# Mixture-of-experts tail: the shared expert's down products five blocks late, and a deeper pipeline over the expert blocks with an unsplit fp32 down product

## The diff under test

1. **Shared expert.** The chunk functions become `shared_gate_up`, `shared_down` and a common order `shared_expert`: step `u` of 16 makes the gate and up products of hidden block `u`, and from `u = 5` on also the down product of tile `u - 5`; five more down products follow. `hs_h` and `hs_l` get a second buffer each, chosen by chunk. Eight weight splits remain (one after every second block), because `We_down` is no longer split. Its loads become 4 + 1 larger DMAs.
2. **Expert blocks.** Rows are turned and split two blocks ahead (`lead` 2), into four `bxT` buffers. `bhT` is one fp32 tile, copied by ACT; DVE no longer makes a remainder. The down product is a single fp32 matmul from `we_d`. DVE, no longer ACT, copies the result to `by`. There are eight `by` buffers.
3. **Row numbers.** POOL copies the last column of `bx` to `bid` (`keep_id`, four blocks ahead), and SP reloads a `bx` buffer once its block is turned and its row numbers are kept.
4. **Buffers and waits.** `yt` moves onto the weights' space. The first expert block no longer waits for the last addition to `h`; the first two hidden turns do (`sh_acc`).

```diff
-        hs_h = la("hs_h", [128, SB, SH], F32R)
-        hs_l = la("hs_l", [128, SB, SH], F32R)
+        we_d = la("we_d", [128, E * D])
+        hs_h = [la(f"hs_h{n}", [128, SB, SH], F32R) for n in range(2)]
+        hs_l = [la(f"hs_l{n}", [128, SB, SH], F32R) for n in range(2)]
...
-        by = [ba(f"by{n}", [BLK, D]) for n in range(4)]
+        bhT = [ba(f"bhT{n}", [HID, BLK]) for n in range(2)]
+        by = [ba(f"by{n}", [BLK, D]) for n in range(BX)]
+        bid = [ba(f"bid{n}", [BLK, 1], U32) for n in range(BX)]
...
-            pipeline(eng, steps, NBLK, BX, 1, 2, BX, begin)
+            pipeline(eng, steps, NBLK, BX, 2, 2, BX, begin)
+
+        def shared_expert(eng, gate_up, down, split=None):
+
+            for u in range(NU + DOWN_LAG):
+                if u < NU:
+                    gate_up(u // SB, u % SB, u)
+                    if split and u % 2 == 0:
+                        split(u // 2)
+                if u >= DOWN_LAG:
+                    down(u - DOWN_LAG)
...
             def load_block(b):
                 if b >= BX:
-                    sp.wait_ge(by_out[b % 4], 16 * ((b - BX) // 4 + 1))
+                    sp.wait_ge(b_turned, b - BX + 1)
+                    sp.wait_ge(id_kept, b - BX + 1)
...
+            def keep_id(b):
+                q = b % BX
+                pool.wait_ge(bx_in[q], 16 * (b // BX + 1))
+                need(pool, by_out[q], 16 * (b // BX))
+                G.tensor_copy(bid[q][:], bx[q][:].bitcast(U32)[:, D:ROW]).then_inc(id_kept, 1)
+
+            ID_LEAD = 4
+            for b in range(ID_LEAD):
+                keep_id(b)
             for b in range(NBLK):
+                if b + ID_LEAD < NBLK:
+                    keep_id(b + ID_LEAD)
+                q = b % BX
                 pool.wait_ge(b_ykept, b + 1)
-                pool.wait_ge(bx_in[b % BX], 16 * (b // BX + 1))
+                pool.wait_ge(id_kept, b + 1)
...
             def block_hi(b, q):
                 act.wait_ge(b_turned, b + 1)
-                need(act, b_gu, b - 1)
+                need(act, b_gu, b - 3)
...
-            blocks(act, [(1, block_hi), (0, block_silu), (-1, block_hhi), (-2, block_keep)])
+            blocks(act, [(2, block_hi), (0, block_silu), (-1, block_hT)])
...
+            def block_keep(b, q):
+                dve.wait_ge(b_y, b + 1)
+                need(dve, by_out[q], 2 * b - 2 * q)
+                V.tensor_copy(by[q][:], bank[6 + q % 2][:, 0:D]).then_inc(b_ykept, 1)
+
+            blocks(dve, [(2, block_lo), (0, block_h), (-2, block_keep)])
...
+            def shared_down(t):
+                c, tt = divmod(t, SB)
+                rows = slice(tt * TT, (tt + 1) * TT)
+                pe.wait_ge(sh_lo, SB * c + SB)
+                need(pe, sh_acc, t - 1)
...
-            pe.wait_ge(sh_acc, NT)
+            pe.wait_ge(sh_silu, NU)
+            pe.wait_ge(sh_h, NU)
...
-                product(bank[6 + par][:, 0:D], [(bhT_h[par][:], bhT_l[par][:], we_h[:, bass.ds(e, D)],
-                                                 we_l[:, bass.ds(e, D)])]).then_inc(b_y, 1)
-
-            blocks(pe, [(1, block_turn), (0, block_gu), (-1, block_hturn), (-2, block_down)], begin=expert_weights)
+                T.matmul(bank[6 + par][:, 0:D], bhT[par][:], we_d[:, bass.ds(e, D)], start=True, stop=True).then_inc(b_y, 1)
+
+            blocks(pe, [(2, block_turn), (0, block_gu), (-1, block_hturn), (-2, block_down)], begin=expert_weights)
```

More of the change, by code:

```diff
@@ L492, in _ @@
                 load_block(b)
-            for q in range(4):
-                sp.wait_ge(by_out[q], 16 * NBLK // 4)
+            for q in range(BX):
+                sp.wait_ge(by_out[q], 16 * NBLK // BX)
             for g in range(NT // YG):
@@ L1018, in _ @@
             dve.wait_ge(weights_known, 2)
[L1020 to L1040, removed]
@@ L1042, in _, with shared_gate_up @@
-            for c in range(NSH):
-                shared_chunk(c)
+            dve.wait_ge(padded, 16 * NT // 2)
+            def shared_gate_up(c, b, u):
+                dve.wait_ge(sh_silu, u + 1)
+                dve.wait_ge(sh_u, u + 1)
+                need(dve, sh_hi, u)
+                need(dve, sh_lo, u)
+                V.tensor_tensor(hs[:], sgl[:], bank[(2 * b + 1) % 4][:, 0:SH], ALU.mult).then_inc(sh_h, 1)
+                dve.wait_ge(sh_hi, u + 1)
+                need(dve, sh_y, 4 * (c - 1))
+                V.tensor_tensor(hs_l[c % 2][:, b, :], hs[:], hs_h[c % 2][:, b, :].bitcast(F32), ALU.subtract).then_inc(sh_lo, 1)
@@ L1229, in _ @@
-            for c in range(NSH):
-                shared_chunk(c)
-            pe.wait_ge(w_lo, NW)
+                for half_, (s_, free) in enumerate(((sh_g, sh_silu), (sh_u, sh_h))):
+                    need(pe, free, u - 1)
+                    cols = [slice((b * KD + k) * 2 * HID + half_ * HID, (b * KD + k) * 2 * HID + (half_ + 1) * HID) for k in range(KD)]
+                    product(bank[(2 * b + half_) % 4][:, 0:SH], [(wsh_h[:, cols[k]], wsh_l[:, cols[k]], hn2T_h[:, k, tok], hn2T_l[:, k, tok])
+                                                                 for k in range(KD)]).then_inc(s_, 1)
@@ new lines, in shared_down @@
+            def shared_down(t):
+                c, tt = divmod(t, SB)
+                rows = slice(tt * TT, (tt + 1) * TT)
+                pe.wait_ge(sh_lo, SB * c + SB)
+                need(pe, sh_acc, t - 1)
+                product(bank[4 + t % 2][0:TT, 0:D], [(hs_h[c % 2][:, b, rows], hs_l[c % 2][:, b, rows],
+                                                      wsh_h[:, SGU + b * D:SGU + (b + 1) * D], wsh_l[:, SGU + b * D:SGU + (b + 1) * D])
+                                                     for b in range(SB)]).then_inc(sh_y, 1)
@@ L1268, in block_hturn @@
                 pe.wait_ge(b_h, b + 1)
-                need(pe, b_hlo, b - 1)
+                need(pe, b_hT, b - 1)
+                if isinstance(b, int) and b < 2:
+                    pe.wait_ge(sh_acc, NT - 1 + b)
                 T.transpose(bank[4 + par][:, 0:BLK], bh[par][:], ident).then_inc(b_hturned, 1)
```

120 lines of the change are left out of this document (49 added, 71 removed).

## The computation

```python
h = patches @ W.T + b                          # 32 images x 49 tokens, D = 256
h = h + differential_attention(layernorm(h))
xt = layernorm(h).reshape(1568, 256)
scores, inds = top_k(softmax(xt @ Wg.T), 2)    # 16 experts, 2 per token; scores normalised to sum 1
y_all[t, e] = (silu(xt @ We_gate[e].T) * (xt @ We_up[e].T)) @ We_down[e].T      # hidden 128
shared = (silu(xt @ Ws_gate.T) * (xt @ Ws_up.T)) @ Ws_down.T                     # hidden 512
out = h + sum_k scores[k] * y_all[inds[k]] + sigmoid(xt @ Wsg.T) * shared
```

## Where the time went without the edit

| what | us |
|---|---|
| timed runs: median (lowest, highest) | 531.88 (524.18, 536.82) |
| profiled execution: span, core 0 | 541.3 |
| first matmul of the shared expert | 347.8 |
| first turn of an expert block (L1243) | 435.7 |
| last indirect DMA of a result block issued (L582) | 517.9 |
| end of the span | 541.3 |

### One profiled run, no edit

How to read it: one execution, slowest core, us unless ns; L and a number is a source line. 1 busy time by engine, 2 the same in 40 slices (tenths; PEclk the granted TensorE clock), 3 DMA queues, 4 the chain that set the end, 5 groups by cost and what they waited for, 6 DMA issues and landing times.

```text
span 541.3 us, 11594 instructions
## 1 busy us (share of the span) xinstructions
PE 398.8 (74%) x3554; PEld 354.9 (66%) x3555; DVE 336.6 (62%) x962; ACT 198.6 (37%) x569; POOL 149.2 (28%) x209
## 2 busy tenths in 40 slices
PE   4777768788897878878778885568686877887910
PEld 5766657677786767767667664567676877876800
DVE  2888842637677777778687775672635644444537
ACT  4433354314243334334342222330422445555600
POOL 2534441011112121212111112066740015445420
PEclk9899969958798989899998886589898999889865
DMA  7323445532615161625435010482230004343247
GB/s 249 89 72 86 158 57 103 69 57 46 118 41 115 46 119 43 101 60 91 79 53 120 9 50 0 174 345 67 74 112 14 1 20 133 93 125 112 72 126 231
DMA packets 50985, 50.48 MB, mean 93 GB/s; under 512 B 30442, under 2 KB 43502, under 8 KB 50816
## 3 DMA queue, kind: packets, MB, share of 16 engines
q1 hardware_dynamic: 46080, 38.25, 29.8%
q0 software_dynamic: 4864, 11.71, 7.0%
HBM read 23.59 MB, written 15.34 MB: 72 GB/s over the span
## 4 chain that ended last, share of the span: by engine, by line
issue 44%; PE 15%; DVE 12%; SPq 7%; POOL 6%; DMA 5%; another core or an unknown queue 5%; ACT 4%; POOLq 1%; DVEq 0%; ACTq 0%
PE bank L1081 8%; SPq L455 5%; PE pair L1081 2%; DMA Ks<-parts 2%; POOL picked L582 2%; POOL sq L535 2%; PE bank L1243 1%; DVE h L1071 1%; DMA wg_sb<-wg 1%; DMA picked<-by,bx 1%; DMA yt<-picked 1%; DVE h L1069 1%; ACT we_h L710 1%; DVE hs L1027 1%
## 5 line engine op out<-in xcount | busy, mean ns | idle before, releaser
L1167 PE MATMUL pair<-vx,PT 98*128 98x128 f32 x512 | 82.2, 311 | 32.4 <-DVE on L893 32.3
L1167 PEld LDWEIGHTS pair<-vx,PT 98*128 98x128 f32 x512 | 73.1, 220 | 37.6 <-ACT PT L668 29.8
L870 DVE TENSOR_REDUCE smax<-bank 128x8 f32<-128x392 f32 x64 | 36.0, 562 | 52.4 <-PE bank L1147 51.6
L582 POOL DMA_INDIRECT picked<-by,bx x40 | 39.3, 983 | 79.9 <-ACT by L752 63.3
L668 ACT ACTIVATE PT<-bank 98x512 f32<-98x512 f32 x64 | 38.2, 597 | 62.0 <-PE bank L1156 60.0
L535 POOL TENSOR_TENSOR sq<-att 128x256 f32<-128x256 f32 x16 | 9.7, 609 | 160.1 <-DVE att L903 160.1
L1156 PE MATMUL bank<-cs,Sm 128*98 128x128 f32 x256 | 44.6, 302 | 0.0
L576 POOL DMA_INDIRECT slots_x<-hn2x,slot_u x32 | 34.3, 1073 | 27.4 <-DVE slot_u L1001 17.9
L1092 PE MATMUL bank<-wt_h,x_h 128*98 128x256 f32 x96 | 29.9, 311 | 10.9 <-DVE wt_l L762 6.8
L1048 DVE TENSOR_TENSOR bxT_l<-bank,bxT_h 128x256 fp32r<-128x256 f32 x40 | 17.0, 425 | 30.3 <-ACT bxT_h L735 24.2
L877 DVE TENSOR_TENSOR Sm<-bank,smax 128x392 f32<-128x392 f32 x64 | 35.0, 548 | 1.2
(11 more groups left out here) (188 smaller groups left out, 1162.0 us busy)
## 6 DMA issues: line engine op xcount, KB each, us to landing
we_raw<-we SPq DMA_DIRECT2D x12, 512.0 KB, 7.3
slots_x<-pad POOLq DMA_DIRECT2D x8, 642.5 KB, 6.5
bx<-slots_x SPq DMA_DIRECT2D x40, 128.5 KB
xr<-xt SPq DMA_DIRECT2D x16, 294.0 KB, 2.8
Qs<-parts SPq DMA_DIRECT2D x96, 49.0 KB
Ks<-parts SPq DMA_DIRECT2D x96, 49.0 KB
vx<-vst SPq DMA_DIRECT2D x64, 52.1 KB
yt<-picked SPq DMA_DIRECT2D x16, 196.0 KB
```

Of the source, the lines that this page charges most:

```text
L582: G.indirect_dma_start(out=picked, out_offset=bass.IndirectOffsetOnAxis(ap=bx[b % BX][:].bitcast(U32)[:, D:ROW], axis=0), in_=by[b % 4][:] ...
L870: V.tensor_reduce(smax[b][:], s3, AX.X, ALU.max).then_inc(maxed, 1)
L1167: last = T.matmul(bank[4 + b][:, m * 2 * VN:(m + 1) * 2 * VN].rearrange("p (j n) -> p j n", j=2), PT[b][:, m, :], vx[n][:, :, h0:h0 + VN], ...
```

## On the chip

The edit saved 3.8% of the run time.

The changed kernel took 507.65 us, the median of four runs (505.48 to 509.83), against 529.38 us (524.18 to 536.82, four runs) of the kernel before on the same chip: a ratio of 0.9615 with a 95% interval of 0.9553 to 0.9678. It is faster, and the 512.0 forecast lies 4.3 us above it. A second measurement gave 504.24 (ratio 0.9542, 0.9469 to 0.9614).

A forecast was written before the change was run, and what follows sets the result against it. No engine was full in the shared expert; waits held the blocks. After the change PE was to bound the first, POOL just ahead of PE the second: -14.4 - 5.0 = -19.4 us off the median, 512 us, range 500 to 526.

The forecast's parts named there:

- Half clock ... I take two: Shared expert: of four stretches of some 3.4 us, each costing half at half clock, two were counted, adding 3.4 us.
- Late starts ... I keep 8: Shared expert: silu of chunks 1 and 2 starting some 4 us after its product was ready, adding 8 us.
- The saving of 14.4: Shared expert: down products five blocks late bring the first block turn to 421.3 against 435.7, -14.4 us.
- The base: Whole kernel: the profiled execution lay 9.4 us above the timed median; the same saving was taken off the median, giving 512.5.
- POOL's copy: Expert blocks: copying row numbers makes POOL's interval 1.80 us per block, 77.2 against 82.2, -5.0 us, POOL just bounding.
- PE as the bound of the blocks: Expert blocks: PE late next at 73.4 us (1.7 fill + 60 + 6.7 + 5), -7.5, or 74.7 to POOL's end point.
- The price of the fp32 product: Expert blocks: one fp32 down product takes 0.45 us against 0.35, +0.10 per block, making 1.50 us per block on PE.
- Waits on `by` and `bx` in the middle of groups: Expert blocks: eight result buffers and early release of bx remove both kinds of wait inside groups, 12 us.
- A: Rival, shared expert: late starts last until the scatter has drained; saving 3.7 + 5.0 = 8.7, so 523 us; chance 0.17.
- B: Rival, expert blocks: POOL clearly bounds at 2.2 us per block, +10.6; with the shared expert's gain 528 us; chance 0.10.
- C: Rival, expert blocks: slower, POOL at 2.99 us per block, +27 in sum, 559 us; chance 0.06.
- D: Rival, both stages: no half clock or late start in the shared expert, PE bounding blocks, -24.2 - 7.5, 500 us; chance 0.12.

The follow-up runs named there:

- Experiment 2: The changed kernel with the shared expert back in chunk order (four gate and up products, then four down products), all else as changed: 530.8 us, ratio 1.0082.
- experiment 6: The changed kernel with the down product as one fp32r matmul instead of fp32, leaving out its low-order part: 496.74 us, ratio 0.9444.
- experiment 5: The changed kernel with POOL's copy of the row numbers made twice, the second into a tile nobody reads: 506.54 us, ratio 0.9636.
- experiments 1: The kernel before, unchanged, run once more: 527.06 us, ratio 1.0017; its profile, with span 525.7, is the second profile of before.

## Looking back

### Why the prediction was right, and where it was not

- **The shared expert: size right by luck, two terms wrong.** The working had 409.9 for the first turn without disturbances, and added 3.4 of half clock at restarts and 8 of late starts. Measured: 410.5, with neither. After 356.9 PE was granted 1.00 throughout, and no start was remote. The terms that failed are "Half clock ... I take two" and "Late starts ... I keep 8". The saving of 14.4 came out (14.3 against the second profile) because the profile of before had disturbances of its own that were set against them: its stage was 11 us longer than in the second profile. Against the profile that the sum was made on, 14.4 was 11 too little; that it agrees with the other one is luck. Experiment 2 shows that the saving is the order's.
- **The base.** The forecast took its saving off the median and not off the profiled execution. That was worth most: from 541.3 the same sum gave 521.9 for an execution that took 503.7.
- **POOL's copy: mis-sized.** The step took a DMA interval of 1.80, from one row in which a copy followed idle time; the full price of the copy next to full gaps was counted. The floor is 1.33, since the copy lies almost wholly in the 0.30 that stands between the DMAs anyway (experiment 6), and a second copy still fits in 1.48 (experiment 5). The lower bound of 1.28 was nearly right.
- **PE as the bound of the blocks** was given as the second in line, 74.7 us to the same point. It was the first, at 69.3. The price of the fp32 product held: 0.45 forecast, 0.43 measured. Too high were the 5 us for half clock, of which none was there, the gaps (6.7, measured 5.0) and the 40 blocks (60, measured 59.2); what the way in and out of the pipeline takes was 2.1 too low (3.0 in the forecast, 5.1 measured).
- **Waits on `by` and `bx` in the middle of groups.** All gone, as forecast. The 12 us counted for them were those of one execution; against the second profile the whole stage gives 6.7, and PE's waits for `bx` there were 2.7 us. That `bx` is the one that matters and four `by` buffers do was not foreseen; the two were priced together.
- **No wait before the first turn, less on ACT, splits that go:** the 0.81 went as forecast, and another of 0.81 came at the third turn; less on ACT and the splits that went cost and gave nothing that shows. That the splits which stay got a worse place was not in the working (experiment 2).
- **The rivals.** A (late starts grow): none were there. B and C (POOL at 2.2 or 2.99): POOL has a floor of 1.33. D (both gains in full) named what the profile shows, full clock, no late start and PE bounding the blocks, but priced it from the first profile at 31.7 us; the medians differ by 21.7. Of the marks given for "right", the order on PE, the waits, the four gaps and the two records came true; the first turn (418 to 425), the blocks' interval (1.5 or more) and their stage (75 to 78 us) were all set too high.

Open: what makes the remote starts of one execution. The second profile of before had none, and no experiment brought them about. Medians of equal programs lay 3.4 us apart (507.65 and 504.24); in their two profiles 4.1 us of difference stand ahead of the shared expert, and why is open.

### What to carry to other kernels

Where each chunk ends in a product that needs the last of a long chain of other engines, put the next chunk's independent products ahead of it; the lag must be long enough for the whole chain, and one step too few gave 2.6 us back in the profile here, 6.6 in the medians. Before subtracting a stall from a median, profile the kernel once more: a stall that one execution has and the next has not is not the change's to save. An engine with gaps between its long operations can take a short one for nearly nothing, so bound its cost by running it twice.

### What the hardware showed that was not expected

- The same matmuls of the shared expert took PE 61.3 us of busy time at a granted clock of 0.95 with the lag, 64.8 at 0.90 before, and 70.1 at 0.83 in chunk order. With the lag all of the lower clock lies in the first 5.7 us of the stage. Of the eight waits shown in experiments 1 and 2, five cost their length and then some half-clock matmuls (0.53 us records, not 0.36, behind 4.16, 2.17, 4.93, 3.80 and 3.74 us), and three did not (2.09, 2.03 and 3.82).
- A column copy on POOL costs next to nothing between indirect DMAs: interval 1.28 without it, 1.33 with it.
- Loading offsets into PE registers costs by the load more than by the offset: two loads of one offset per block added 0.53 us to it, while the gap that goes with a load of 16 was 0.58 to 0.62. Here one large load beats many small ones.
